# Grouping the experts' matrix products on TensorE in a fused attention and expert layer

### Which function is being tuned?

```python
# attention: x = x + attn(layernorm(x))
att = jnp.einsum('bhqd,bhkd->bhqk', q, k) * (1.0 / math.sqrt(hd))
att = jnp.where(causal[None, None, :, :], att, -jnp.inf)
att = jax.nn.softmax(att, axis=-1)
y = jnp.einsum('bhqk,bhkd->bhqd', att, v)
...
# experts: x = x + ffn(layernorm(x))
h = jnp.einsum('bsd,edh->ebsh', x, W1) + b1[:, None, None, :]
h = jax.nn.gelu(h, approximate=False)
y = jnp.einsum('ebsh,ehd->ebsd', h, W2) + b2[:, None, None, :]
out = jnp.einsum('ebsd,bse->bsd', y, combine)
```

### What was edited?

TensorE's instructions of a step are put in another order, and the orders of ScalarE and VectorE are brought in line with it. `up` 3 follows `up` 2 directly. `up` 4 to 7 and `lower` 2 follow `lower` 1, with the first row sums between `up` 5 and 6; scores 10 and 11, which stood behind `lower` 1, come after `lower` 2. The maxima of the next pair are spread differently over the scores that follow. `up` 8 and 9, which stood apart among the scores, come behind the second row sums, ahead of `lower` 3. ScalarE does gelus 4 to 7 after exponential 9 (before: after 11). VectorE does `weigh` 2 ahead of the next pair's first maximum. No instruction is added or taken away.

```diff
--- before.py
+++ after.py
@@ -621,12 +621,12 @@
                 exp(p, 6)
                 exp(p, 7)
                 max_rows(p, 1)
-                for n in range(8, 12):
-                    exp(p, n)
+                exp(p, 8)
+                exp(p, 9)
                 if prev:
                     for n in range(4, 8):
                         gelu(f, n)
-                for n in range(12, NSP):
+                for n in range(10, NSP):
                     exp(p, n)
                 if prev:
                     gelu(f, 8)
@@ -875,12 +875,12 @@
                     front_stats(p + 2)
                 first_sums(p, 1)
                 outputs(p, 0)
+                if prev:
+                    weigh(f, 2)
                 if more:
                     maxima(p + 1, 0, 0, 1)
                 if loads:
                     front_norm(p + 2)
-                if prev:
-                    weigh(f, 2)
                 if more:
                     maxima(p + 1, 0, 1, NMAX)
                     max_cut(p + 1, 0)
@@ -1170,9 +1170,8 @@
                 maxima(p, buf, 1, 3, 4)
                 if prev:
                     up(f, 2)
+                    up(f, 3)
                 maxima(p, buf, 1, 4, 5)
-                if prev:
-                    up(f, 3)
 
                 score(p, buf, 6)
                 score(p, buf, 7)
@@ -1186,35 +1185,31 @@
                 value(p, buf, 4)
                 if prev:
                     lower(f, 1)
-                score(p, buf, 10)
-                score(p, buf, 11)
-                if prev:
                     up(f, 4)
                     up(f, 5)
                 row_sums(p, 0)
 
+                if prev:
+                    up(f, 6)
+                    up(f, 7)
+                    lower(f, 2)
+                score(p, buf, 10)
+                score(p, buf, 11)
+                if more:
+                    maxima(p + 1, 1 - buf, 0, 0, 1)
                 score(p, buf, 12)
                 score(p, buf, 13)
-                if prev:
-                    up(f, 6)
-                    up(f, 7)
-                if more:
-                    maxima(p + 1, 1 - buf, 0, 0, 1)
                 value(p, buf, 5)
-                if prev:
-                    lower(f, 2)
+                if more:
+                    maxima(p + 1, 1 - buf, 0, 1, 2)
                 score(p, buf, 14)
                 value(p, buf, 6)
                 score(p, buf, 15)
                 if more:
-                    maxima(p + 1, 1 - buf, 0, 1, 2)
+                    maxima(p + 1, 1 - buf, 0, 2, 3)
                 score(p, buf, 16)
                 value(p, buf, 7)
-                if more:
-                    maxima(p + 1, 1 - buf, 0, 2, 3)
                 score(p, buf, 17)
-                if prev:
-                    up(f, 8)
                 if more:
                     maxima(p + 1, 1 - buf, 0, 3, 4)
                 score(p, buf, 18)
@@ -1222,14 +1217,14 @@
                 value(p, buf, 8)
                 if more:
                     maxima(p + 1, 1 - buf, 0, 4, 5)
-                if prev:
+                value(p, buf, 9)
+                if more:
+                    maxima(p + 1, 1 - buf, 0, 5, NMAX)
+
+                row_sums(p, 1)
+                if prev:
+                    up(f, 8)
                     up(f, 9)
-                value(p, buf, 9)
-                if more:
-                    maxima(p + 1, 1 - buf, 0, 5, NMAX)
-
-                row_sums(p, 1)
-                if prev:
                     lower(f, 3)
                 if more:
                     max_rows(p + 1, 0)
```

More of the change, by code:

```diff
@@ L1194, in step @@
                 row_sums(p, 0)
-                score(p, buf, 12)
-                score(p, buf, 13)
                 if prev:
@@ L1200, in step @@
                     up(f, 7)
+                    lower(f, 2)
+                score(p, buf, 10)
+                score(p, buf, 11)
                 if more:
                     maxima(p + 1, 1 - buf, 0, 0, 1)
+                score(p, buf, 12)
+                score(p, buf, 13)
                 value(p, buf, 5)
-                if prev:
-                    lower(f, 2)
+                if more:
+                    maxima(p + 1, 1 - buf, 0, 1, 2)
                 score(p, buf, 14)
@@ L1224, in step @@
                     maxima(p + 1, 1 - buf, 0, 4, 5)
-                if prev:
-                    up(f, 9)
                 value(p, buf, 9)
@@ L1232, in step @@
                 if prev:
+                    up(f, 8)
+                    up(f, 9)
                     lower(f, 3)
```

### What did one profiled run look like?

One profiled execution on the slowest core, in us unless ns is written; L12 is line 12 of the kernel. 1 busy time (PEld: TensorE's weight loads), 2 busy tenths in 40 slices (PEclk: granted clock), 3 DMA queues, 4 the chain that ended last, 5 costly groups with the idle time before them and its releaser, 6 DMA issues.

```text
span 511.2 us, 18269 instructions
## 1 busy us (share of the span) xinstructions
PE 427.7 (84%) x7647; PEld 306.0 (60%) x7647; DVE 330.9 (65%) x893; ACT 249.0 (49%) x385; POOL 173.3 (34%) x174
## 2 busy tenths in 40 slices
PE   1436749399999989899999999997999999899886
PEld 1223435256776667657675767665765767577666
DVE  6444634656678757886689478955788468755633
ACT  1203222146646665556645574655455674567351
POOL 4502525133343436343615253422524252320000
PEclk9855755678999999999999899979998999999999
DMA  7590490007500580047104530265004610000000
GB/s 229 145 185 5 117 215 5 3 8 201 129 4 24 146 190 4 24 119 205 13 3 122 162 75 3 66 174 118 3 26 114 180 22 4 23 5 4 21 1 21
DMA packets 53297, 39.83 MB, mean 78 GB/s; under 512 B 19509, under 2 KB 51528, under 8 KB 51656
## 3 DMA queue, kind: packets, MB, share of 16 engines
q1 hardware_dynamic: 53224, 38.74, 30.3%
HBM read 21.30 MB, written 17.04 MB: 75 GB/s over the span
## 4 chain that ended last, share of the span: by engine, by line
PE 50%; DVE 25%; DMA 9%; issue 7%; ACT 4%; SPq 3%; DVEq 0%; ACTq 0%; POOL 0%; POOLq 0%
PE down L1139 14%; PE up L1127 10%; DVE neg_max L735 8%; DMA k_stack<-k_scratch 7%; PE att L1056 6%; PE max L997 3%; PE score L1038 3%; PE max L1004 3%; DVE rsum L780 3%; PE score L1032 2%; PE att L1078 2%; DVE p_sum L759 2%; DVE acc L847 2%; ACT hidden L577 2%; SPq L409 1%
## 5 line engine op out<-in xcount | busy, mean ns | idle before, releaser
L735 DVE TENSOR_REDUCE neg_max<-max 128x4 f32<-128x1024 f32 (+2 forms) x92 | 96.2, 1046 | 70.3 <-PE max L1004 70.3
L571 ACT ACTIVATE probs<-score 128x512 f32<-128x512 f32 (+1 forms) x160 | 83.2, 551 | 89.6 <-PE score L1038 87.1
L489 POOL TENSOR_TENSOR p_sum<-p_sum,probs 128x256 f32<-128x256 f32 (+1 forms) x90 | 86.4, 960 | 99.7 <-ACT probs L571 92.2
L1139 PE MATMUL down<-w_sb,hidden 128*128 128x128 f32 x720 | 93.3, 283 | 3.0 <-ACT hidden L577 3.0
L1139 PEld LDWEIGHTS down<-w_sb,hidden 128*128 128x128 f32 x720 | 85.2, 194 | 10.5 <-ACT hidden L577 6.7
L577 ACT ACTIVATE hidden<-up,b_col 128x512 f32<-128x512 f32 x87 | 57.6, 687 | 56.1 <-PE up L1127 55.7
L847 DVE SCALAR_TENSOR_TENSOR acc<-down,combine,acc 128x128 f32<-128x128 f32 x180 | 50.6, 344 | 42.3 <-PE down L1139 42.2
L1056 PE MATMUL att<-probs,v_diag 128*32 128x256 f32 (+7 forms) x1024 | 60.1, 324 | 3.0 <-ACT probs L571 2.6
L1038 PE MATMUL score<-q_stack,k_stack 51*32 51x160 bf16 (+7 forms) x2048 | 53.9, 235 | 0.0
L1056 PEld LDWEIGHTS att<-probs,v_diag 128*32 128x32 f32 x1024 | 37.8, 144 | 25.9 <-issue 16.6
L489 POOL TENSOR_TENSOR p_sum<-probs 128x896 f32<-128x896 f32 x15 | 31.3, 2090 | 63.6 <-ACT probs L571 63.6
(11 more groups left out here) (149 smaller groups left out, 631.9 us busy)
## 6 DMA issues: line engine op xcount, KB each, us to landing
q_stack<-q_scratch SPq DMA_DIRECT2D x7, 896.0 KB, 5.7
k_stack<-k_scratch SPq DMA_DIRECT2D x7, 896.0 KB, 6.8
q_scratch<-q_parts SPq DMA_DIRECT2D x16, 192.0 KB, 2.9
k_scratch<-k_parts SPq DMA_DIRECT2D x16, 192.0 KB, 3.2
xs<-L_attn_x SPq DMA_DIRECT2D x8, 256.0 KB, 3.1
q_scratch<-q_parts SPq DMA_DIRECT2D x16, 128.0 KB, 2.8
k_scratch<-k_parts SPq DMA_DIRECT2D x16, 128.0 KB, 2.4
v_scratch<-v_tok SPq DMA_DIRECT2D x8, 256.0 KB, 2.5
```

The source lines that it names most:

```text
L489: pool.tensor_tensor(total, sofar, new, ALU.add).then_inc(key_sums, 1)
L571: nc.scalar.activation(probs_of(u, 1)[:, 0, :], score_ps[n % 2][:, 0:UNIT_COLS[u]], ACT.Exp, scale=SCALE).then_inc(exps, 1)
L735: nc.vector.tensor_reduce(neg_max[:, b * NQ + qt, :].rearrange("p (f m) -> p f m", f=2)[:, :, hp:hp + n], ps[:, :, 0:n * keys].rearrange(" ...
L1139: last = mm(banks[e % len(banks)][:, t * C:t * C + C], hidden[:, (e * CH + c) % HIDS, t * P:t * P + P], w2_sb[:, e * CH + c, :], start=(c ...
```

### What were the times without the change?

| | before |
|---|---|
| time, median of 3 runs | 513.48 us (509.42 to 513.9) |
| time of the profiled execution | 513.05 us |
| its span | 511.2 us |
| TensorE matmul (PE), busy | 427.7 us, 84% |
| VectorE (DVE), busy | 330.9 us, 65% |
| ScalarE (ACT), busy | 249.0 us, 49% |
| GpSimd (POOL), busy | 173.3 us, 34% |
| mean granted clock of TensorE | 0.903 |

### Faster or slower?

Change in run time: +14.6%.

| | before | after |
|---|---|---|
| time, median | 513.47 us (509.42 to 513.9) | 585.64 us (584.0 to 588.74) |
| ratio after to before, 95% interval | | 1.1457 (1.1399 to 1.1516) |
| profiled execution, its span | 513.05 us, 511.2 us | 588.74 us, 586.9 us |
| TensorE matmul (PE), busy | 427.7 us | 466.1 us |
| mean granted clock of TensorE | 0.903 | 0.811 |

The change makes the kernel 72 us slower. No engine has more to do: the counts of instructions are the same, and ScalarE and GpSimd are busy as long as before (VectorE, 8 us longer). TensorE is busy 38 us longer with the same matmuls. So two things are to be found: where TensorE waits, and where its clock falls.

What follows compares the result with a forecast made beforehand. TensorE is busy some 50 of 54 us, but a ring of cross-engine waits governs where the change acts. Terms 1.4 + 1.85 - 0.8 - 1.1 give +1.4 us a step, +2.7 with full key-sum delay; likeliest +2.0, +14 over seven: 527 us, range 507 to 539.

Steps and rivals of the forecast that it cites:

- what late exponentials delay: Second half of a step: later exponentials 10 and 11 start GpSimd's key sums 1 to 1.5 us later, row sums about as much.
- The wait of the third down run for the gelus of up 8 and 9: Ahead of down 3: table load 1.28 us and two gelus 1.27, covered only by up 9 (0.7): +1.85 us a step.
- Up 8 and 9 behind the second row sums: These runs leave the middle, where they stood between other waits, and come behind the second row sums: +1.4 us a step.
- The seams saved where products of the experts are joined: Five seams between float32 expert products and small attention products, estimated 1.9 us a step; two counted, 0.8 us saved.
- The projection's wait for the division falls away: At the projection: its wait for VectorE's division, about 0.8 us a step, now lies under the moved work.
- part of the division itself is hidden as well: Part of the 1.77 us reciprocal also lies under the moved work; with the projection's wait, -0.8 to -1.5 us a step.
- The table load: Ahead of the gelus of up 8 and 9, ScalarE has exponentials' tables and must load others: 1.28 us.

### Why was the prediction wrong?

The prediction had the direction (slower) and was off by a factor of five in size: 527 us, +14, where 585.6 us, +72, was measured, far above its upper bound of 539.

The main cause is the late scores 10 and 11 with their exponentials. Moved alone in the kernel before, behind up 7 and the four gelus, they cost 45.6 us (513.8 to 559.4 us); put back alone in the changed kernel, they give 36.9 us (585.6 to 548.8 us; 43 us by the ratios to the kernel before on each chip). The exponentials come behind four gelus and a table load of 1.28 us, score 12 waits 1.76 us for them, and VectorE, in order, waits 4.19 us at a copy that reads them and that stands ahead of the division; value 5 then waits 2.02 us for the division. With the copy moved behind the division the kernel took 562.8 us, so the division's part is 23 us (28 by the ratios). Behind these waits TensorE's clock falls from 2.4 to 1.2 GHz, for some 17 us in the step read closely and 14 to 20 in the others.

- **The step that failed: what late exponentials delay.** The prediction followed them to GpSimd's key sums only, which were to delay the row sums by up to 1.3 us a step. It didn't follow them to score 12, which waits 1.76 us for exponential 10, nor into VectorE's order, where the copy that needs exponentials 10 and 11 stands ahead of the division. GpSimd's first sum of the second half did start 2 us later (10.7 us behind the end of down 1, the second of the experts' second products, where it was 8.6 before), but no row sums waited for it in the changed kernel.
- **What had no term at all: the clock.** All durations were taken from rows at full speed. Over five steady steps the mean step grew by 10.8 us: 5.5 are longer busy time for the same 955 matmuls, 5.4 are idle time. That the clock itself counts was shown by work added to the two waits (twelve products a step): the kernel became 10.7 us faster, 574.9 us. In what steps a wait brings the clock down isn't settled: there, the same wait of 1.41 us was followed by a fall in one step and by none in another. The Trainium skill, "TensorE: Matmul & The Clock Gate", section "A second HAM failure mode: psum-queue depth-cycling", tells of another kernel, with bf16 products of 512 columns, in which frequent short idling between groups of matmuls makes the clock go to and fro between its two levels. The trace agrees: the waits in front of the fall are 1.76 and 2.02 us, and the granted clock goes between 1.00 and 0.50 in every step.
- **The wait of the third down run for the gelus of up 8 and 9, +1.85 us a step: wrong.** That run (down 3) reads the hidden chunks of up 6 and 7. It started right behind up 9, without a wait.
- **Up 8 and 9 behind the second row sums, +1.4 us a step: the sign held, as a small part.** Put back into the middle alone, they gave 4.6 us of the 72 (about 10 by the ratios), 0.7 to 1.4 us a step.
- **The seams saved where products of the experts are joined, -0.8 us a step: not shown as a gain.** A joined pair at full clock still takes 1.41 us, as before, and 2.34 us where the clock had fallen; none of the runs isolates the saving, and the time shows no trace of it.
- **The projection's wait for the division falls away: right for the wait.** It went from 6.0 to 1.5 us in the span. That part of the division itself is hidden as well isn't isolated.
- **The table load was costed right, and put at the wrong place.** It takes 1.28 us, and it is the one ahead of exponential 10 that TensorE waits for. The Trainium skill, "ScalarE activation tables: per-element evaluation and per-set limits", section "What a function is on this engine", puts two functions of different sets 1283 ns apart; this case's 22 loads have a mean of 1283 ns.

With the late scores put back, 548.8 us are still 32 us more than the kernel before took on that chip, 516.9. Up 3 put back as well gave 542.4 us, a difference that isn't told apart. What the rest of the change costs is read from the traces only. In that last kernel TensorE waits 16.6 us in the span for VectorE's row maxima (6.3 before) and 5.4 us for GpSimd's key sums (0.5 before), in one step 0.9 and 1.25 us shortly ahead of up 8 and 9, and in four of the five steady steps the clock falls in the middle or there. Over five steps the mean step is 59.1 us against 54.9, 1.8 us by idle time and 2.5 by longer busy time. Which of the remaining moves (up 4 to 7 and down 2 in one run, up 8 and 9, the maxima of the next pair, the addition of down 2) brings these waits and falls wasn't tried one by one, and stays open.

### What carries over to other kernels?

Before a producer is moved later, go through the queues of all its consumers: an engine that runs in order passes the delay on to everything behind the first instruction that waits, also to work that was long ready. Where TensorE is close to always busy, new waits may cost about twice their length: with the late scores alone moved in the kernel before, 3.4 us of waits made the mean step 6 us longer, as the clock fell and the matmuls behind ran at half speed for a while; so cost both the wait and the stretch behind it at either level of the clock.

### What did the runs show of the hardware that was not expected?

Two waits of 1.76 and 2.02 us, close together, were followed by some 17 us at half clock, in which TensorE was busy for two stretches of 4 us without a gap. With only the late scores moved, where 16 products of 128 columns (down 2) stand right behind value 5, the low stretch was about 7 us. That what stands behind a fall decides how long it lasts is argued from these two kernels and not shown by itself.

In these runs the length of one wait doesn't tell whether the clock falls. With the two waits filled, a wait of 1.41 us was followed by a fall in one step and by none in another of the same order. With the late scores put back, the same small products ran at a clock of 1.00 in three of five steady steps; in another it fell behind three waits of 0.3 to 0.5 us within 4 us. And the same 234 matmuls, in the same order, took 11.24 us at clock 1.00 and 13.71 us at 0.75.
